# A mixture-of-experts layer with the gelu output as the stationary operand of its second product

**Profiler page.** One profiled execution on the slowest core, in us unless ns is written; L12 is line 12 of the kernel. 1 busy time (PEld: TensorE's weight loads), 2 busy tenths in 40 slices (PEclk: granted clock), 3 DMA queues, 4 the chain that ended last, 5 costly groups with the idle time before them and its releaser, 6 DMA issues.

```text
span 7537.2 us, 74679 instructions
## 1 busy us (share of the span) xinstructions
PE 3344.6 (44%) x28875; PEld 2229.1 (30%) x29867; DVE 2416.5 (32%) x5340; ACT 1211.1 (16%) x2711; POOL 2650.1 (35%) x2593
## 2 busy tenths in 40 slices
PE   5777676761499999754754144551000000000000
PEld 5666666661322222544644032331000000000000
DVE  7645455447111222743750010112111111111117
ACT  2232223221111222422431010110000000000000
POOL 0000000003400000032025746546777777777760
PEclk8888788875566888877965555555555555555555
DMA  0022222220100000000301111111111111111113
GB/s 24 7 27 30 29 30 27 30 29 15 8 0 0 0 0 3 0 13 10 23 12 46 17 38 30 43 39 30 18 22 17 17 17 17 17 17 17 17 24 100
DMA packets 280242, 162.21 MB, mean 22 GB/s; under 512 B 173870, under 2 KB 260703, under 8 KB 277663
## 3 DMA queue, kind: packets, MB, share of 16 engines
q1 hardware_dynamic: 193054, 115.95, 7.7%
q0 software_dynamic: 82016, 33.49, 4.4%
q10 hardware_dynamic: 4896, 8.92, 0.4%
HBM read 85.99 MB, written 72.18 MB: 21 GB/s over the span
## 4 chain that ended last, share of the span: by engine, by line
PE 37%; issue 18%; another core or an unknown queue 14%; POOL 14%; DVE 11%; ACT 4%; DMA 1%; ACTq 0%; SPq 0%; DVEq 0%; POOLq 0%
PE bank L379 37%; POOL arena L367 14%; DVE arena L1172 1%; DVE arena L1177 1%; ACT arena L843 1%; DVE arena L1324 0%; DVE arena L1054 0%; DVE ln_stat L1053 0%; DVE ln_stat L1056 0%; DVE arena L948 0%; POOL arena L375 0%; ACT arena L772 0%; DVE arena L1058 0%; DVE arena L1175 0%
## 5 line engine op out<-in xcount | busy, mean ns | idle before, releaser
L379 PE MATMUL bank<-arena 64*64 64x64 f32 (+11 forms) x26758 | 3044.8, 306 | 1444.3 <-issue 414.2
L379 PEld LDWEIGHTS bank<-arena 64*64 64x64 f32 (+6 forms) x26758 | 1866.6, 166 | 1965.8 <-issue 1419.7
L367 POOL DMA_INDIRECT arena<-node_table,arena x2048 | 2121.4, 1036 | 911.7 <-issue 629.2
L700 PE MATMUL bank<-ident,arena 128*20 128x128 f32 x3 | 0.8, 409 | 1994.7 <-remote 1994.7
L347 POOL MEMSET arena<- 128x512 f32 x1 | 0.5, 530 | 1734.3 <-DVE h_res L1038 1734.3
L353 POOL DMA_INDIRECT arena<-sorted_keys,key_block_idx x128 | 121.1, 946 | 1344.9 <-DVE key_block_idx L1129 1303.3
L700 PEld LDWEIGHTS bank<-ident,arena 128*20 128x20 f32 x3 | 0.3, 111 | 1994.9 <-remote 1994.9
L1222 DVE COPY arena<-arena 128x4 f32<-128x4 f32 x32 | 5.6, 174 | 1317.7 <-DMA arena<-node_table,arena 1317.4
L379 PE MATMUL bank<-ident,arena 128*128 128x128 f32 (+2 forms) x2048 | 306.2, 323 | 234.4 <-ACT arena L814 79.6
L1103 DVE TENSOR_TENSOR arena<-arena,bank 128x512 f32<-128x512 f32 x256 | 176.2, 689 | 728.8 <-PE bank L379 715.3
L379 PEld LDWEIGHTS bank<-ident,arena 128*128 128x128 f32 (+2 forms) x2048 | 271.6, 194 | 273.3 <-DVE arena L1178 106.0
(11 more groups left out here) (356 smaller groups left out, 2820.5 us busy)
## 6 DMA issues: line engine op xcount, KB each, us to landing
arena<-node_table,arena POOLq DMA_INDIRECT x2048
sums_sorted<-arena SPq DMA_DIRECT2D x32, 768.0 KB
expert_out<-arena SPq DMA_DIRECT2D x64, 256.0 KB
arena<-expert_out SPq DMA_DIRECT2D x16, 1024.0 KB, 5.6
sort_exchange<-arena SPq DMA_DIRECT2D x14, 1024.0 KB, 4.2
arena<-in_x_dram ACTq DMA_DIRECT2D x34, 256.0 KB, 3.5
edge_dst_terms<-arena SPq DMA_DIRECT2D x1, 4096.0 KB, 20.9
xT_d<-arena SPq DMA_DIRECT2D x32, 128.0 KB
```

Source lines behind the costliest of these rows:

```text
L367: G.indirect_dma_start(out=rch[:,j%NB,c,:],out_offset=None,in_=tbl, in_offset=bass.IndirectOffsetOnAxis(ap=gidx[:,j*CW+c:j*CW+c+1],axis=0) ...
L379: mm=lambda o,a,b,st=True,sp_=True: nc.tensor.matmul(o,a,b,start=st,stop=sp_,skip_group_check=True)
```

**Starting point.**

| what | value |
|---|---|
| time, median of 3 (lowest to highest) | 7657.77 us (7561.71 to 7705.73) |
| span of the profiled execution | 7537.2 us |
| PE (TensorE matmul) busy | 3344.6 us (44%) |
| PEld (TensorE weight load) busy | 2229.1 us (30%) |
| DVE (VectorE) busy | 2416.5 us (32%) |
| ACT (ScalarE) busy | 1211.1 us (16%) |
| POOL (GpSimd) busy | 2650.1 us (35%) |

**Task.**

```python
logits = jnp.einsum('bsd,de->bse', xn, Wr) + br          # 8 experts
top_vals, top_idx = jax.lax.top_k(logits, 2)
w = jax.nn.softmax(top_vals, axis=-1)
w_full = jnp.einsum('bsk,bske->bse', w, jax.nn.one_hot(top_idx, 8))
y = 0
for e in range(8):                                       # every expert on every token
    h = gelu(xn @ W1[e] + b1[e])                         # 64 -> 128
    y_e = h @ W2[e] + b2[e]                              # 128 -> 64
    y = y + y_e * w_full[..., e, None]
```

**Patch.** The gelu output becomes the stationary operand of the second product: for each 128 tokens one matmul with `hT` stationary (128 x 128) and W2 moving (64 columns), so that the result has tokens on partitions. Two experts share a PSUM bank; banks 2 and 3 of a lane alternate. VectorE multiplies a bank with the gates, which are one number for each token and expert there, and adds the products up in SBUF (`tm`, `acc`), then adds the sum to `H`. The output biases, times the gates, get a small product of their own and are added to `H` straight from PSUM. The selector products, their constants, the copy by ScalarE and the turning back are gone.

```diff
-        big=bump(A0,C0); xTa=big([NT//2,P]); sel=big([8,P])
+        big=bump(A0,C0); xTa=big([NT//2,P])
...
-            B.hT=big([2,512]); B.hS=take([2,512]); B.oT=take([512])
-            B.h,B.g,B.y,B.bk=(sem(f"ffn0_{n}_{l}") for n in ("hidden","gates_spread","summed","turned_back"))
-            B.ge,B.ev,B.mu,B.ha=(sem(f"ffn0_{n}_{l}") for n in ("gelu","sum_copied","gated","added"))
+            B.hT=big([2,512]); B.tm=take([2,512]); B.acc=take([512])
+            B.h,B.y=(sem(f"ffn0_{n}_{l}") for n in ("hidden","expert_out"))
+            B.ge,B.mu,B.ad=(sem(f"ffn0_{n}_{l}") for n in ("gelu","gated","added"))
...
@@ -597,40 +597,32 @@
                         t=8*(2*b+k//2)+2*u+k%2
                         r=mm(PS[(4,5,0,1)[b%4]][32*k:32*k+32,u*P:(u+1)*P],wfa[:,t:t+4,:].rearrange("p a b -> p (a b)"),ident[:,:])
                 r.then_inc(s_wt,1)
-            pe.wait_ge(s_ws,8); pe.wait_ge(s_xs,NK); pe.wait_ge(s_fc,1)
+            pe.wait_ge(s_ws,8); pe.wait_ge(s_xs,NK)
             LAST=8*NK
             def hidden(l,n):
                 B=FL[l]; s=HALVES[l][1]
                 if n>=2: pe.wait_ge(B.ge,n-1)
                 mm(B.ps[n%2][:,:],fw1[s,n%8,:],xTa[s,4*(n//8):4*(n//8)+4,:].rearrange("p u t -> p (u t)")).then_inc(B.h,1)
-            def spread(l,n):
-                B=FL[l]; k=n//8; s=32*((k%2)*2+l)
-                if n: pe.wait_ge(B.mu,n)
-                mm(B.ps[2][:,:],sel[s:s+8,n%8,:],gT[s:s+8,k//2,:]).then_inc(B.g,1)
-            def summed(l,n):
-                B=FL[l]; e=n%8; k=n//8; s=32*((k%2)*2+l); o=HALVES[e%2][1]
-                pe.wait_ge(B.mu,n+1)
-                if e==0:
-                    if k: pe.wait_ge(B.ha,k)
-                    mm(B.ps[3][0:D,:],fb2[s:s+8,:],gT[s:s+8,k//2,:],True,False)
-                mm(B.ps[3][o,:],fw2[:,e,:],B.hS[:,n%2,:],e==1,e>=6).then_inc(B.y,1)
-            def back(l,k):
-                B=FL[l]
-                pe.wait_ge(B.ev,k+1)
-                for u in range(4): r=mm(B.ps[3][:,u*D:(u+1)*D],B.oT[:,u*P:(u+1)*P],i2)
-                r.then_inc(B.bk,1)
+            def biased(l,k):
+                B=FL[l]; s=32*((k%2)*2+l); m=5*k
+                if m>=2: pe.wait_ge(B.mu,m-1)
+                for u in range(4): r=mm(B.ps[2+m%2][:,u*D:(u+1)*D],gT[s:s+8,k//2,u*P:(u+1)*P],fb2[s:s+8,:])
+                r.then_inc(B.y,1)
+            def expert(l,n):
+                B=FL[l]; e=n%8; m=5*(n//8)+1+e//2; o=(e%2)*256
+                if e%2==0 and m>=2: pe.wait_ge(B.mu,m-1)
+                pe.wait_ge(B.ge,n+1)
+                for u in range(4): r=mm(B.ps[2+m%2][:,o+u*D:o+(u+1)*D],B.hT[:,n%2,u*P:(u+1)*P],fw2[:,e,:])
+                r.then_inc(B.y,1)
             for n in range(2):
                 for l in range(2): hidden(l,n)
-            for l in range(2): spread(l,0)
             for n in range(LAST):
-                for l in range(2):
-                    if n%8==0 and n: back(l,n//8-1)
-                    summed(l,n)
-                    if n+1<LAST: spread(l,n+1)
+                if n%8==0:
+                    for l in range(2): biased(l,n//8)
+                for l in range(2): expert(l,n)
                 for l in range(2):
                     if n+2<LAST: hidden(l,n+2)
-            for l in range(2): back(l,NK-1)
-            for B in FL: pe.wait_ge(B.ha,NK); pe.wait_ge(B.ge,LAST); pe.wait_ge(B.mu,LAST)
+            for B in FL: pe.wait_ge(B.mu,5*NK); pe.wait_ge(B.ge,LAST)
 
             pe.wait_ge(s_w2,16*8)
             with pe.Fori(0,AI) as i:
@@ -788,15 +780,9 @@
             for n in range(8*NK):
                 for B in FL:
                     act.wait_ge(B.h,n+1)
-                    if n>=2: act.wait_ge(B.mu,n-1)
+                    if n>=2: act.wait_ge(B.y,9*((n-2)//8)+(n-2)%8+2)
                     A.activation(B.hT[:,n%2,:],B.ps[n%2][:,:],ACT.Gelu,bias=fb1[:,n%8:n%8+1]).then_inc(B.ge,1)
-                if n%8==0 and n or n==8*NK-1:
-                    k=n//8-1 if n<8*NK-1 else NK-1
-                    for B in FL:
-                        act.wait_ge(B.y,8*k+8)
-                        if k: act.wait_ge(B.bk,k)
-                        A.copy(B.oT,B.ps[3][:,:]).then_inc(B.ev,1)
-            for B in FL: act.wait_ge(B.ha,NK)
+            for B in FL: act.wait_ge(B.ad,5*NK)
             norm_act(2)
             s_=slice
             with act.Fori(0,AI) as i:
@@ -1064,11 +1050,6 @@
             V.tensor_scalar(iom,iot[:,:],-8.0,None,ALU.add)
             V.memset(wfa[:,NT:NT+4,:],0.0)
             V.tensor_copy(i2[0:D],ident[0:D,0:D]); V.tensor_copy(i2[D:P],ident[D:P,D:P])
-            lk(V.tensor_scalar(pm_i,rowp_i[:,:],31,None,ALU.bitwise_and))
-            lk(V.tensor_copy(pm,pm_i))
-            lk(V.tensor_scalar(t8[:,0,:],iot[:,:],pm[:,0:1],None,ALU.is_equal))
-            V.tensor_copy(sel,t8[:,0,:].unsqueeze(2).broadcast_to((P,8,P))).then_inc(s_fc,1)
-            dve.wait_ge(s_fc,1)
             dve.wait_ge(s_fw,16*10)
             g8=lambda t: t.unsqueeze(2).broadcast_to((P,GC,8)); r8=lambda t: t.unsqueeze(1).broadcast_to((P,GC,8))
             for c in range(2):
@@ -1090,18 +1071,31 @@
                 lk(V.tensor_tensor(q1,q1,g8(w12[:,1,:]),ALU.mult))
                 V.tensor_tensor(wfa[:,c*GC:(c+1)*GC,:],q0,q1,ALU.add).then_inc(s_gw,1)
                 dve.wait_ge(s_gw,c+1)
-            for x in range(8*NK+1):
+            e2=lambda t: t.rearrange("p (e u d) -> p e u d",e=2,u=4)
+            for k in range(NK):
+                hv=[H[:,8*k:8*k+8,:].rearrange("p (u a) d -> p u a d",a=2)[:,:,l,:] for l in range(2)]
                 for l,B in enumerate(FL):
-                    if x%8==1 and x>1 or x==8*NK:
-                        k=x//8-1
-                        dve.wait_ge(B.bk,k+1)
-                        v=H[:,8*k:8*k+8,:].rearrange("p (u a) d -> p u a d",a=2)[:,:,l,:]
-                        V.tensor_tensor(v,v,B.ps[3][:,0:256].rearrange("p (u d) -> p u d",u=4),ALU.add).then_inc(B.ha,1)
-                    if x<8*NK:
-                        dve.wait_ge(B.ge,x+1); dve.wait_ge(B.g,x+1)
-                        if x>=2: dve.wait_ge(B.y,x-1)
-                        V.tensor_tensor(B.hS[:,x%2,:],B.hT[:,x%2,:],B.ps[2][:,:],ALU.mult).then_inc(B.mu,1)
-            for B in FL: dve.wait_ge(B.ha,NK); dve.wait_ge(B.y,8*NK); dve.wait_ge(B.bk,NK); dve.wait_ge(B.ge,8*NK); dve.wait_ge(B.ev,NK)
+                    dve.wait_ge(B.y,9*k+1)
+                    V.tensor_tensor(hv[l],hv[l],B.ps[2+(5*k)%2][:,0:256].rearrange("p (u d) -> p u d",u=4),ALU.add).then_inc(B.mu,1)
+                for q in range(4):
+                    m=5*k+1+q
+                    for l,B in enumerate(FL):
+                        w=wfa[:,8*k:8*k+8,2*q:2*q+2].rearrange("p (u a) e -> p a e u",a=2)[:,l].unsqueeze(3).broadcast_to((P,2,4,D))
+                        dve.wait_ge(B.y,9*k+2*q+3)
+                        if q==0 and k: dve.wait_ge(B.ad,5*k)
+                        V.tensor_tensor(e2(B.tm[:,q%2,:] if q else B.acc),e2(B.ps[2+m%2][:,:]),w,ALU.mult).then_inc(B.mu,1)
+                    if q:
+                        for l,B in enumerate(FL):
+                            dve.wait_ge(B.mu,m+1)
+                            if q>1: dve.wait_ge(B.ad,5*k+q-1)
+                            V.tensor_tensor(B.acc,B.acc,B.tm[:,q%2,:],ALU.add).then_inc(B.ad,1)
+                for l,B in enumerate(FL):
+                    dve.wait_ge(B.ad,5*k+3)
+                    V.tensor_tensor(B.acc[:,0:256],B.acc[:,0:256],B.acc[:,256:512],ALU.add).then_inc(B.ad,1)
+                for l,B in enumerate(FL):
+                    dve.wait_ge(B.ad,5*k+4)
+                    V.tensor_tensor(hv[l],hv[l],B.acc[:,0:256].rearrange("p (u d) -> p u d",u=4),ALU.add).then_inc(B.ad,1)
+            for B in FL: dve.wait_ge(B.ad,5*NK); dve.wait_ge(B.y,9*NK); dve.wait_ge(B.ge,8*NK)
             norm(H[:,:,:],xn)
 
             V.memset(eps[:,:],EPS)
```

More of the change, by code:

```diff
@@ L168, in lanes @@
             return [Lane(PS[l*banks:(l+1)*banks],sem(f"{pref}_pe_{l}"),sem(f"{pref}_act_{l}"),sem(f"{pref}_dve_{l}"),first) for l in range(n)]
-        big=bump(A0,C0); xTa=big([NT//2,P]); sel=big([8,P])
+        big=bump(A0,C0); xTa=big([NT//2,P])
         take=bump(C0+8192,D0)
         GC=NT//2; lgs=take([GC,8]); t8=take([GC,8]); q0=take([GC,8]); q1=take([GC,8]); lg2=take([GC,8])
-        m1=take([GC]); m2=take([GC]); i1=take([GC]); dd0=take([GC]); w12=take([2,GC]); iom=take([8]); pm_i=take([1],I32); pm=take([1])
+        m1=take([GC]); m2=take([GC]); i1=take([GC]); dd0=take([GC]); w12=take([2,GC]); iom=take([8])
         wfa=take([NT+4,8]); gT=take([8,512])
@@ L176, in prog @@
             B=Lane(PS[4*l:4*l+4],None,None,None,0); FL.append(B)
-            B.hT=big([2,512]); B.hS=take([2,512]); B.oT=take([512])
-            B.h,B.g,B.y,B.bk=(sem(f"ffn0_{n}_{l}") for n in ("hidden","gates_spread","summed","turned_back"))
-            B.ge,B.ev,B.mu,B.ha=(sem(f"ffn0_{n}_{l}") for n in ("gelu","sum_copied","gated","added"))
+            B.hT=big([2,512]); B.tm=take([2,512]); B.acc=take([512])
```

(6 more changed lines are left out.)

**Outcome.** Faster: a run takes 2.7% less time than it did.

The changed kernel takes 7334.87 us (median; 7325.05 to 7346.08), the kernel before 7609.74 us (median of four executions; 7544.54 to 7705.73). The ratio is 0.9733, with a 95% interval of 0.9682 to 0.9784: faster by 2.7%. The profiled spans are 7323.1 and 7537.2 us, 214.1 us apart: the profiled execution of the kernel before was quicker than its median, so the traces account for 214 of the 275 us between the medians.

A forecast was written before the change was run, and what follows sets the result against it. TensorE was taken to bound the 950 us stage; 154 + 287 + 36 = 477 us of products would remain at the high clock, giving 7658 - 475 = 7183 us. Predicted 7180 us, range 7080 to 7340.

The forecast's parts named there:

- TensorE bounds the stage, and what it gives up comes off the end: Gelu-to-last-addition stage, 950 us: TensorE busy without a break, other engines do nothing there the next stage awaits, so savings shorten it.
- VectorE and ScalarE stay hidden: In each block of 30 us of the new stage, VectorE needs 12 us and ScalarE 11, so both stay behind TensorE.
- The products left over cost 477 us at the high clock: TensorE's remaining stage work: 256 x 0.60 + 1024 x 0.28 + 128 x 0.28 = 154 + 287 + 36 us.
- The high clock for nearly all of it: New stage: with no TensorE wait at block ends, where the old clock fell, high clock nearly throughout; stage about 475 us.
- With half of the stage at the low clock, about 7400 us: Alternative case for the new stage: half of it at the low clock gives a program time of about 7400 us.
- The strongest way to the other side: weight loads keep the clock at 1.2 GHz: Dense weight loads hold 1.2 GHz throughout (about 950 us) and VectorE's block-end chain stalls the banks: about 7680 us.

**Why the prediction was right about the stage and wrong about the clock.**

The time fell, 7334.87 us against 7609.74, but by 275 us where about 475 were forecast. **The cause of the measured outcome:** the change takes away over two fifths of TensorE's work in this stage (about 743 us at 2.4 GHz before, 413 after), and TensorE then does what is left at half the clock. The stage took 950 us at a mean granted clock of 0.76 before and 738 us at 0.52 after; with the bias products spread over all 128 rows of the array, and nothing else in the stage changed, it took 413 us at 1.00 and the program 7004 us. The low clock thus keeps 325 us. At 2.4 GHz on both sides the change would be worth about 743 - 413 = 330 us; the 743 is an estimate, 16 times the 46.4 us of two blocks of the old form that ran at that clock.

- *TensorE bounds the stage, and what it gives up comes off the end.* Right. TensorE is busy 46.00 of 46 us after the change too, and the stage is shorter by 212 us of the 214 us between the two spans.
- *VectorE and ScalarE stay hidden.* Right: about 11 and 10 us of 46, and TensorE waits for neither.
- *The products left over cost 477 us at the high clock.* Too high by 64 us: at that clock the stage took 413 us. An expert product (128 x 128 stationary, 64 moving columns) costs 277.0/1122 = 0.25 us there instead of 0.28, a hidden one 141.1/250 = 0.56 instead of 0.60, which makes 429 us of the 477. The rest is overlap: the busy times of the two shapes add up to 418.1 us in a window of 400 us, so prices read from them are too high as terms of a sum. The old prices were read from 8 and 30 records that stood between products of another shape.
- *The high clock for nearly all of it.* This is the step that failed. The clock was 1.00 for the first 30 us and 0.50 for the other 710. The prediction saw in the old trace that the clock fell at the ends of blocks, where TensorE waited, and concluded that a stream without waits keeps it up. A wait does drop it: with one of at most 1.9 us by the profile at the end of each block, put into the kernel with the 128-row bias products, the clock fell at the first and the stage took 766 us. But at the ends of the old blocks there were also products with 8 stationary rows, and the changed kernel opens each block with eight of those. Here they dropped the clock without any pause, at the second block: with 128 rows instead of 8, or with the bias products left out (stage 384 us), it did not fall once. The old trace also has falls inside a block, in a stretch (2204 to 2252 us) in which TensorE had no wait (window in us, its length, busy us of PE, PEld, DVE, ACT and POOL, then the granted clock):

```profile
2212.00:2216.00 4.00, 4.00 (x8) 0.73 (x6) 0.69 (x1) 1.22 (x2) 0.00 (x0) 0.61 0.00 0
2216.00:2220.00 4.00, 4.00 (x9) 1.21 (x10) 0.97 (x2) 0.05 (x1) 0.00 (x0) 0.93 0.00 0
2220.00:2224.00 4.00, 4.00 (x8) 0.58 (x4) 0.41 (x1) 1.27 (x2) 0.00 (x0) 0.61 0.00 0
```

- *With half of the stage at the low clock, about 7400 us.* All but 30 us of it ran at the low clock and the program still took 7335. The price at the low clock was put at twice 477 = 954 us and was 738, and the forecast started from 7658 us, where the median of before is 7610 now. That the time lies in the range, just under its upper end of 7340, is luck: these misses offset a good part of the one of the clock.
- *The strongest way to the other side: weight loads keep the clock at 1.2 GHz.* The low clock came, but not from the loads: as many loads ran at 1.00 for 413 us in the kernel with 128-row bias products (busy 297 of 400 us). Nor did VectorE stall the banks: TensorE had no wait.

What the old form had that the new one lacks is a way back. In the second half of the old stage the clock falls at a block's end and returns, eight times within about 10 us, for example:

```profile
2534.00:2538.00 4.00, 3.39 (x6) 0.80 (x6) 0.42 (x1) 0.00 (x0) 0.00 (x0) 0.50 0.02 4
2538.00:2542.00 4.00, 4.00 (x8) 1.00 (x6) 0.69 (x1) 0.00 (x0) 0.00 (x0) 0.50 0.00 0
2542.00:2546.00 4.00, 4.00 (x10) 0.77 (x6) 0.09 (x1) 1.27 (x2) 0.00 (x0) 0.76 0.00 0
2546.00:2550.00 4.00, 4.00 (x11) 1.08 (x10) 1.29 (x2) 1.26 (x2) 0.00 (x0) 1.00 0.01 2
```

In the new form one fall is for good. Computing every hidden product twice brought it back after each of 10 falls (mean clock 0.97) and took 7134 us: 252 products more, 201 us less. In that run the bias products of the other six blocks did not drop the clock at all. Running the hidden products of the two lanes one after the other, each on 64 rows, did not bring it back: 0.50 from 2104 to 3000 us, 7612 us.

The Trainium skill, "TensorE: Matmul & The Clock Gate", section "What's actually happening", says that the chip sets the clock by how busy TensorE has lately been. If busy is read as the profile's busy time, this trace does not agree: 46.00 of 46 us busy, and 0.50 for 710 us. The Trainium skill, "TensorE: Matmul & The Clock Gate", section "HAM oscillation — how this bites in real kernels", lays a falling clock to waits between bursts of products. The run with a wait at each block's end agrees: the clock fell behind the first wait, of 1.9 us, and with 15.6 us of waits in all the stage was 353 us longer.

Left open is what decides whether 8-row products drop the clock, and what in a stream brings it back. The bias products of the first block did not, in the changed kernel, and the old trace has 8-row products at the high clock too: from 2645 to 2685 us, at 0.98, its selector products took 15.7 of the 40 us. Whether those also held the old clock down elsewhere was not tried. Replacing only the old form's bias products by 128-row ones gave 850 us at 0.86 instead of 950 at 0.76 and the program 7454 us in one execution, below all executions of the old kernel; but these differ by 161 us among themselves. What makes them differ was not tried.

**What to carry to other kernels.**

Price a stage that TensorE bounds at both levels of its clock, and say which products and which waits stand at the places where the clock fell in the old trace; a change that takes out the waits and keeps products with few rows may leave a cause in. Ask as well what in the new stream brings the clock back: here the same stream ran at 2.4 GHz for all of 413 us or at 1.2 GHz for 710 us, depending on eight small products per block. Where a product uses only a few rows, spreading it over all 128, with zeros in one of the operands, costs no columns, and was worth 331 us here.

**What the runs showed of the hardware.**

- A TensorE that the profile shows as busy without a break can stay at 1.2 GHz for 710 us.
- Eight products in a row (four for each lane) with 8 x 128 stationary and 64 moving columns dropped the clock without a pause of TensorE, in the changed kernel at the second block and, with every hidden product computed twice, in 10 of 16 blocks. Over 128 rows, with zeros in the bias and at 1.8 us a block, they did not in any block, as long as TensorE had no wait.
- Few rows alone do not drop it: selector products with 8 rows took 15.7 of 40 us of the kernel before at 0.98.
- The clock depends on what went before: hidden and expert products, started at 1.00, held it over 374 us in the kernel without bias products; started at 0.50, behind a wait, they stayed there for 44 us without a break.
- Added work can pay: 252 more products of 512 columns took 201 us off the program, since they brought the clock back to 0.97.
